# The Newton step of the reciprocal roots moves from VectorE to GpSimd, in a six-layer transformer kernel

## The chip, the core and the metric

One Trainium2 chip, of which the kernel uses one core. Five engines work side by side, each through its own list of instructions, and meet at semaphores: TensorE (PE in the profile; PEld are its weight loads), VectorE (DVE), ScalarE (ACT), GpSimd (POOL) and SyncE (SP). The metric is the time on the device of one execution in microseconds (us), of which a median of several runs is given.

## The reference, cut to what matters

The first part (a scan with phases) and the two outer layer normalisations are the same in both kernels and are left out here. The change lies in the second part, six layers of windowed attention and a gated feed-forward on 8 sequences of 512 tokens with 128 channels:

```python
def l2norm(t):
    return t / jnp.maximum(jnp.linalg.norm(t, axis=-1, keepdims=True), 1e-12)

def attn_layer(x, Wqkv, qs, ksc, Wo):
    q, k, v = jnp.split(x @ Wqkv, 3, -1)             # 16 heads of 64
    q = l2norm(q) * qs
    k = l2norm(k) * ksc
    q = q * cos * scale + rotate_half(q) * sin * scale
    k = k * cos * inv + rotate_half(k) * sin * inv
    out = local_attention(q, k, v)                   # windows of 32, a softmax over 64 keys
    return out @ Wo

def ffn_layer(x, g, bln, W1, b1, W2, b2):
    mu = x.mean(-1, keepdims=True)
    var = ((x - mu) ** 2).mean(-1, keepdims=True)
    xn = (x - mu) / jnp.sqrt(var + 1e-05) * g + bln
    a, gate = jnp.split(xn @ W1 + b1, 2, -1)
    return a * jax.nn.gelu(gate, approximate=False) @ W2 + b2

for i in range(DEPTH):                               # DEPTH = 6
    x = attn_layer(shift_tokens(x), ...) + x
    x = ffn_layer(shift_tokens(x), ...) + x
```

Two places need a reciprocal root: the norms of q and k (32 numbers a token: 16 heads each) and the standard deviation of the feed-forward's normalisation (one number a token).

## The kernel before, in words

`attention_layers` keeps the residual of all eight sequences in SBUF (`XT`). It works in tiles of 128 tokens, four tiles (t = 0 to 3) to a sequence, eight sequences to a layer, six layers: 192 tiles and 48 sequences. Each engine has its own function with a `body` for one sequence, written out by hand in the order in which this engine shall do it. Nothing plans the order at run time; `Event` semaphores connect the engines, each with a count per tile (`n`) or per sequence (`it`). Sequences 2 to 6 of a layer run in a loop in which the sequence's residual is addressed by a register; the other three of a layer (the first, the second and the last, which is called closing here when another layer follows) are written out with fixed addresses.

The tiles overlap. While tile n is projected, rotated and squared, tile n-1 is turned, scored and exponentiated, tile n-2 is mixed with the values, and tile n-3 is projected out. The feed-forward of the sequence before runs in tile 3 of the present one. What each engine does in one tile, by its lines:

- PE: turn_qk (L1310) of tile n-1, map_heads (L1347) of n-3, project(2) and project(3) (L1294 to L1296) of n, turn_qk again, scores (score(0), score(1): L1331, L1336) of n-1, mix_windows (L1318) of n-2, then project(0) and project(1) of tile n+1. In tile 3 it turns the normalised rows back (L1427) and does the feed-forward (L1364 to L1371). project(j) waits for ACT's square of the product that held its bank before.
- DVE: per quarter j of q and k two products with the rotation tables (L930, L932); the transposition of tile n-2's probabilities (L879) behind j = 1, once POOL has weighed them; sums of squares over each head (L943); the clamp of these sums (L956); add_attention (L890); then find_top(0) (L974), three Newton instructions (L980, L982, L984), find_top(1) (L974), the subtraction of the maximum (L1000), the sums of the exponentials (L1012) and their reciprocal (L1015). In tile 3 also norm_statistics (L896 to L907) behind j = 2, norm_scale (L913 to L919) behind j = 3, the low part of the normalised rows (L1006) and the gate's products (L993).
- ACT: squares (L1074), copies out of PSUM (L1081, L1085, L1093, L1113), staging of the next tile (L1064, L1067), exponentials (L1174), and `root`: Ln (L1118) and Exp with the scale -0.5 (L1120). In tile 3 it scales the feed-forward's rows (L1150), scales them again when they are turned (L1168), and does the gelu (L1099).
- POOL: in `prepare` the rotation's sums (L1235) for j = 0, 1, the low part of the next tile's input (L1227, stage_low), the sums for j = 2, 3, and then, once `inv` is there, four products of q and k with it (L1242); in `weigh` two products of the probabilities of tile n-1 with the reciprocal sums (L1250). The weighed probabilities are what DVE transposes in the next tile.

The root is made twice as exact by one Newton step, inv = y (1.5 - 0.5 x y y), where y is ACT's result and x the clamped sum. For q and k this reads in the DVE body:

```python
                    if cur:
                        wait(dve, rooted, n)
                        dve.scalar_tensor_tensor(out=h, in0=y, scalar=-0.5, in1=y, op0=ALU.mult, op1=ALU.mult).then_inc(norm_step.sem, 1)
                        wait(dve, norm_step, n, 1)
                        dve.tensor_tensor(h, h, x, ALU.mult).then_inc(norm_step.sem, 1)
                        wait(dve, norm_step, n, 2)
                        dve.scalar_tensor_tensor(out=y, in0=h, scalar=1.5, in1=y, op0=ALU.add, op1=ALU.mult).then_inc(norm_step.sem, 1)
                    if l1:
                        find_top(1)
```

## Time and profile before

| | |
|---|---|
| median of 3 runs | 3758.48 us (3757.07 to 3764.88) |
| profiled execution | 3763.28 us, its span 3761.5 us |
| mean granted clock of PE | 0.974 |
| instructions | 89445 |
| attention and feed-forward part | from about 413 us to 3720 us of the span |

The span runs from the first to the last instruction; some 2 us of the execution's time lie around it. A timeline row has the start, the duration, the engine, the line in the kernel, the operation, the tile written <- the tiles read, the size in partitions x elements, and how many instructions were merged; in brackets stands the idle time before it and whose work ended it. Two rows of one engine may overlap by about 0.1 us, since an instruction is entered before the one before it has drained. A row of the groups has after the bar the busy time, the mean of one in ns, and the idle time before them.

### The profile page before, as it was taken

The page shows a single profiled execution, that of the slowest core. Times are in us where ns is not written, and L with a number is a line of the kernel's source. Part 1 is how long each engine was busy: PE and PEld are TensorE (multiplying, and loading weights), DVE is VectorE, ACT ScalarE, POOL GpSimd, SP SyncE. Part 2 cuts the span into 40 slices and gives each one's busy share as a digit, 9 for nine tenths or more (in the row PEclk, how much of TensorE's full clock was granted, in tenths as well). Part 3 has the DMA queues.
Part 4 walks back from the last instruction along what each step waited for, and adds up shares of the span by engine and source line. Part 5 has one row for each costly group of instructions (what it writes and reads, how often), then busy time and mean ns, then how long its engine had stood idle before and what let it go on. Part 6 is the DMA issues. An engine that isn't in the chain of part 4 may idle for free. (4 is left out here: it accounts for less than half of the span.)

```text
span 3761.5 us, 89445 instructions
## 1 busy us (share of the span) xinstructions
PE 3344.8 (89%) x30146; PEld 2416.6 (64%) x30338; DVE 3340.9 (89%) x6733; ACT 2774.7 (74%) x5562; POOL 2330.7 (62%) x2188
## 2 busy tenths in 40 slices
PE   6888599998999998999998989998999998999995
PEld 2444466676666666766666767666667676666774
DVE  6997799999889999889999889999889998999994
ACT  5665478777778787777787777877777877777774
POOL 1222476676676766666766667666667676676671
PEclk9999799999999999999999999999999999999997
DMA  1000110000100000100000100000100000000000
GB/s 55 0 0 0 41 26 0 0 0 5 27 3 0 0 0 5 27 3 0 0 0 5 27 2 0 0 0 5 27 2 0 0 1 5 3 1 0 0 1 23
DMA packets 29152, 28.04 MB, mean 7 GB/s; under 512 B 8596, under 2 KB 26306, under 8 KB 27618
## 3 DMA queue, kind: packets, MB, share of 16 engines
q1 hardware_dynamic: 28898, 24.85, 2.6%
q8 instruction: 135, 2.21, 0.2%
q14 instruction: 119, 0.97, 0.1%
HBM read 22.75 MB, written 2.10 MB: 7 GB/s over the span
## 5 line engine op out<-in xcount | busy, mean ns | idle before, releaser
L1235 POOL TENSOR_TENSOR b_qk<-b_qk,b_other 128x512 f32<-128x512 f32 x768 | 967.4, 1281 | 226.6 <-DVE b_other L932 226.6
L1242 POOL TENSOR_TENSOR b_qk<-b_qk,b_inv 128x512 f32<-128x512 f32 x768 | 799.0, 1072 | 424.8 <-DVE b_inv L984 424.8
L1347 PE MATMUL b_mix<-b_y,b_wvo 128*128 128x128 f32 x6144 | 774.8, 280 | 40.4 <-ACT b_y L1093 40.4
L1347 PEld LDWEIGHTS b_mix<-b_y,b_wvo 128*128 128x128 f32 x6144 | 728.7, 195 | 74.6 <-ACT b_y L1093 74.6
L930 DVE TENSOR_TENSOR b_qk<-b_proj,b_table 128x512 f32<-128x512 f32 x768 | 524.7, 683 | 51.3 <-PE b_proj L1296 20.6
L1074 ACT ACTIVATE b_sq<-b_proj 128x512 f32<-128x512 f32 x768 | 447.1, 599 | 151.4 <-DVE b_other L932 145.5
L943 DVE TENSOR_REDUCE b_ss<-b_sq 128x8 f32<-128x512 f32 x768 | 487.0, 670 | 46.3 <-ACT b_sq L1074 31.4
L932 DVE TENSOR_TENSOR b_other<-b_proj,b_table 128x512 f32<-128x512 f32 x768 | 521.7, 679 | 0.0
L1085 ACT ACTIVATE b_kT<-b_turned 64x512 f32<-64x512 f32 x768 | 450.2, 586 | 4.6
L1336 PE MATMUL b_scores<-b_kT,b_qT 128*32 128x128 f32 x12288 | 415.2, 276 | 28.4 <-issue 0.7
L1310 PE MATMUL b_turned<-ident,b_qk 128*128 128x128 f32 x3072 | 418.0, 279 | 20.5 <-issue 12.4
L1250 POOL TENSOR_TENSOR b_prob<-b_prob,b_total 128x512 f32<-128x512 f32 x384 | 399.9, 1062 | 53.5 <-DVE b_total L1015 53.5
L1294 PE MATMUL b_proj<-b_w_hi,b_x_hi 128*128 128x512 f32 x768 | 372.9, 486 | 64.5 <-ACT b_sq L1074 37.3
L1174 ACT ACTIVATE b_prob<-b_prob 128x512 f32<-128x512 f32 x384 | 232.3, 631 | 262.8 <-DVE b_prob L1000 262.8
L1310 PEld LDWEIGHTS b_turned<-ident,b_qk 128*128 128x128 f32 x3072 | 357.5, 143 | 98.0 <-issue 32.1
L1318 PE MATMUL b_turned<-b_probT,b_keys 32*128 32x512 f32 x1536 | 381.2, 613 | 0.5 <-DVE XT L890 0.5
L1318 PE MATMUL b_mix<-b_probT,b_keys 32*128 32x512 f32 x1536 | 381.2, 613 | 0.0
L1336 PEld LDWEIGHTS b_scores<-b_kT,b_qT 128*32 128x32 f32 x12288 | 312.1, 109 | 104.6 <-issue 104.6
L1294 PEld LDWEIGHTS b_proj<-b_w_hi,b_x_hi 128*128 128x128 f32 x768 | 146.0, 190 | 299.8 <-issue 179.7
L1227 POOL TENSOR_TENSOR b_x_lo<-b_xs,b_x_hi 128x128 fp32r<-128x128 f32 x192 | 87.8, 457 | 384.6 <-ACT b_x_hi L1067 384.6
L1296 PE MATMUL b_proj<-b_w_hi,b_x_lo 128*128 128x512 f32 x768 | 307.4, 400 | 0.0
L1295 PE MATMUL b_proj<-b_w_lo,b_x_hi 128*128 128x512 f32 x768 | 306.8, 400 | 0.0
(206 smaller groups left out, 6133.8 us busy)
## 6 DMA issues: line engine op xcount, KB each, us to landing
b_wqk<-in_Wqkv_dram SPq DMA_DIRECT2D x6, 1024.0 KB, 5.2
b_wvT<-in_WvT_dram SPq DMA_DIRECT2D x6, 512.0 KB, 7.6
b_wo<-in_Wo_dram SPq DMA_DIRECT2D x6, 512.0 KB, 9.4
a_xin<-in_xT_dram SPq DMA_DIRECT2D x1, 2048.0 KB, 7.9
a_xtok<-in_x_dram SPq DMA_DIRECT2D x8, 256.0 KB, 6.7
out_dram<-c_tok SPq DMA_DIRECT2D x8, 256.0 KB, 2.3
b_wqk<-in_W_dram SPq DMA_DIRECT2D x6, 341.0 KB, 2.9
b_qk_scale<-in_qk_scale_dram SPq DMA_DIRECT2D x6, 128.0 KB, 5.2
```

The lines of the kernel that those rows point to most:

```text
L930: dve.tensor_tensor(qk[:, i, j, :].rearrange("p (h c d) -> p h c d", c=2, d=DH // 2), heads, cos, ALU.mult)
L932: dve.tensor_tensor(other[:, j, :].rearrange("p (h c d) -> p h c d", c=2, d=DH // 2), heads[:, :, ::-1, :], sin, ALU.mult).then_inc(rotate ...
L943: dve.tensor_reduce(ss[:, 8 * k:8 * k + 8], sq[:, k, :].rearrange("p (h d) -> p h d", d=DH), AX.X, ALU.add).then_inc(squares_summed.sem, 1)
L1074: act.activation(sq[:, j, :], proj[j % 2][:, :], ACT.Square).then_inc(squared.sem, 1)
L1085: cp = act.activation(kT[ch, o, pairs, h, WIN:], turned[j % 2][ch, :, :], ACT.Identity)
L1235: pool.tensor_tensor(qk[:, i, j, :], qk[:, i, j, :], other[:, j, :], ALU.add).then_inc(rope_summed.sem, 1)
L1242: pool.tensor_tensor(x, x, inv[:, i, 8 * j:8 * j + 8].unsqueeze(2).to_broadcast([P, 8, DH]), ALU.mult).then_inc(normed.sem, 1)
L1294: pe.matmul(proj[j % 2][:, :], x_hi[:, i, :], w_hi[:, cols], start=True, stop=False)
L1310: mm = pe.transpose(turned[j % 2][:, c, :], qk[:, (t - 1) % 2, j, P * c:P * c + P], ident[:, :])
L1318: mm = pe.matmul(windows[w].rearrange("p (h q) -> p h q", q=WIN), keys[q, (t - 2) % TILES, b, :], probT[q, :, b, :], start=(b == 0), stop= ...
L1336: mm = pe.matmul(scores[q, j, P * c:P * c + P].rearrange("p (n k) -> p n k", n=2), qT[:, 4 * j + c, q], kT[:, (t - 1) % 2, 4 * j + c, :, W ...
L1347: mm = pe.matmul(mix[:, 0, 0:P], wvo[:, 2 * c + h, :], y[:, c, h, :], start=(h == 0 and c == 0), stop=(h == 1 and c == PAIRS - 1))
```

## The change

ACT's Exp gets a bias of ln(2^(-1/3)), so that what it gives is z = s y with s = 2^(-1/3), s^3 = 0.5. Then (3 s^2 - x z^2) z is y (1.5 - 0.5 x y y). The constants 3 s^2, 0 and ln s are made once, in a tile `newton` of three columns. In the POOL body four products and differences per tile of q and k stand where its wait for the norm was, and six per sequence for the feed-forward stand ahead of the rotation's sum of j = 2 in tile 3; DVE keeps the clamp, and gets one wait, for the Newton step of the tile before, ahead of its first sum of squares. find_top(0) and find_top(1) follow each other directly now.

```diff
+        newton = sb("newton", [P, 3])
+        three, zero, shrunk = (newton[:, k:k + 1] for k in range(3))
+        shrink = 2.0 ** (-1.0 / 3.0)
...
-        norm_step = event("norm_step", 4)
+        norm_step = event("norm_step", 5)
...
-        f_norm_step, f_normed = event("f_norm_step", 8), event("f_normed")
+        f_norm_step, f_normed = event("f_norm_step", 10), event("f_normed")
...
+            for value, at in ((3.0 * shrink * shrink, three), (0.0, zero), (float(np.log(shrink)), shrunk)):
+                dve.memset(at, value)
...
-                    def norm_scale():
-
-                        v, y, h = ss[:, 32:], inv[:, i, 32:], half[:, 32:]
-                        wait(dve, f_rooted, it - 1)
-                        dve.scalar_tensor_tensor(out=h, in0=y, scalar=-0.5, in1=y, op0=ALU.mult, op1=ALU.mult).then_inc(f_norm_step.sem, 1)
-                        wait(dve, f_norm_step, it - 1, 4)
-                        dve.tensor_tensor(h, h, v, ALU.mult).then_inc(f_norm_step.sem, 1)
-                        wait(dve, f_norm_step, it - 1, 5)
-                        dve.scalar_tensor_tensor(out=y, in0=h, scalar=1.5, in1=y, op0=ALU.add, op1=ALU.mult).then_inc(f_norm_step.sem, 1)
-                        wait(dve, f_norm_step, it - 1, 6)
-                        dve.scalar_tensor_tensor(out=shift[:, :], in0=mv[:, :, 0], scalar=-1.0, in1=y,
-                                                 op0=ALU.mult, op1=ALU.mult).then_inc(f_norm_step.sem, 1)
...
                             if prev and t == 3 and j == 3:
                                 add_attention()
-                                norm_scale()
...
+                                if k == 0:
+                                    wait(dve, norm_step, n - 1)
                                 dve.tensor_reduce(ss[:, 8 * k:8 * k + 8], sq[:, k, :].rearrange("p (h d) -> p h d", d=DH),
...
                     if l1:
                         find_top(0)
-                    if cur:
-                        ...
-                    if l1:
                         find_top(1)
...
-                        act.activation(y, z, ACT.Exp, scale=-0.5).then_inc(ready.sem, 1)
+                        act.activation(y, z, ACT.Exp, bias=shrunk, scale=-0.5).then_inc(ready.sem, 1)
...
+                def norm_scale(i):
+
+                    v, y, h = ss[:, 32:], inv[:, i, 32:], half[:, 32:]
+                    wait(pool, f_rooted, it - 1)
+                    pool.tensor_tensor(h, y, y, ALU.mult).then_inc(f_norm_step.sem, 1)
+                    wait(pool, f_norm_step, it - 1, 4)
+                    pool.tensor_tensor(h, h, v, ALU.mult).then_inc(f_norm_step.sem, 1)
+                    wait(pool, f_norm_step, it - 1, 5)
+                    pool.tensor_tensor(h, h, three.to_broadcast([P, TILES]), ALU.subtract).then_inc(f_norm_step.sem, 1)
+                    wait(pool, f_norm_step, it - 1, 6)
+                    pool.tensor_tensor(h, h, y, ALU.mult).then_inc(f_norm_step.sem, 1)
+                    wait(pool, f_norm_step, it - 1, 7)
+                    pool.tensor_tensor(shift[:, :], mv[:, :, 0], h, ALU.mult).then_inc(f_norm_step.sem, 1)
+                    pool.tensor_tensor(y, zero.to_broadcast([P, TILES]), h, ALU.subtract).then_inc(f_norm_step.sem, 1)
+
                 def prepare(t, n, i):
 
                     for j in range(4):
+                        if prev and t == 3 and j == 2:
+                            norm_scale(i)
                         wait(pool, rotated, n, j)
                         pool.tensor_tensor(qk[:, i, j, :], qk[:, i, j, :], other[:, j, :], ALU.add).then_inc(rope_summed.sem, 1)
                         if j == 1 and (t < TILES - 1 or following is not None):
                             stage_low(t + 1)
+                    x, y, h = ss[:, 0:32], inv[:, i, 0:32], half[:, 0:32]
+                    wait(pool, rooted, n)
+                    pool.tensor_tensor(h, y, y, ALU.mult).then_inc(norm_step.sem, 1)
+                    wait(pool, norm_step, n, 1)
+                    pool.tensor_tensor(h, h, x, ALU.mult).then_inc(norm_step.sem, 1)
+                    wait(pool, norm_step, n, 2)
+                    pool.tensor_tensor(h, three.to_broadcast([P, 32]), h, ALU.subtract).then_inc(norm_step.sem, 1)
+                    wait(pool, norm_step, n, 3)
+                    pool.tensor_tensor(y, h, y, ALU.mult).then_inc(norm_step.sem, 1)
                     wait(pool, norm_step, n)
```

## Rows read from the trace of the kernel before

**Rows 1.** The page, part 1: engine, busy us, share, instructions.

```profile
PE 3344.8 (89%) x30146; PEld 2416.6 (64%) x30338; DVE 3340.9 (89%) x6733; ACT 2774.7 (74%) x5562; POOL 2330.7 (62%) x2188
```

**Rows 2.** DVE's timeline, tiles 1 and 2: start us, us, engine, line, operation.

```profile
1306.62 0.19 DVE L956 SCALAR_TENSOR_TENSOR b_ss<-b_ss 128x32 f32<-128x32 f32 x1
...
1307.64 0.18 DVE L980 SCALAR_TENSOR_TENSOR b_half<-b_inv 128x32 f32<-128x32 f32 x1
...
1308.09 0.19 DVE L984 SCALAR_TENSOR_TENSOR b_inv<-b_half,b_inv 128x32 f32<-128x32 f32 x1
...
1308.20 0.68 DVE L974 TENSOR_REDUCE b_top<-b_scores 128x8 f32<-128x512 f32 x1
...
1314.29 1.29 DVE L879 STREAM_TRANSPOSE b_probT<-b_prob 128x512 f32<-128x512 f32 x2
...
1320.59 0.19 DVE L956 SCALAR_TENSOR_TENSOR b_ss<-b_ss 128x32 f32<-128x32 f32 x1
```

**Rows 3.** Timelines of PE and its loads, tile 1; [idle before <- releaser].

```profile
1306.92 1.08 PE L1336 MATMUL b_scores<-b_kT,b_qT 128*32 128x128 f32 x32
...
1315.56 0.19 PEld L1294 LDWEIGHTS b_proj<-b_w_hi,b_x_hi 128*128 128x128 f32 x1 [0.51 <-ACT b_sq L1074]
```

**Rows 4.** Timelines of PE and DVE: a fixed-address sequence, then a tile 0.

```profile
1514.91 1.08 PE L1336 MATMUL b_scores<-b_kT,b_qT 128*32 128x128 f32 x32
...
1528.75 1.08 PE L1336 MATMUL b_scores<-b_kT,b_qT 128*32 128x128 f32 x32
...
1516.06 0.68 DVE L974 TENSOR_REDUCE b_top<-b_scores 128x8 f32<-128x512 f32 x1
...
1359.15 1.08 PE L1336 MATMUL b_scores<-b_kT,b_qT 128*32 128x128 f32 x32
...
1360.52 0.68 DVE L974 TENSOR_REDUCE b_top<-b_scores 128x8 f32<-128x512 f32 x1
```

**Rows 5.** Timelines of DVE, POOL and ACT in tile 3.

```profile
1334.96 0.65 DVE L913 SCALAR_TENSOR_TENSOR b_half<-b_inv 128x4 f32<-128x4 f32 x1
...
1335.65 1.20 DVE L915 TENSOR_TENSOR b_half<-b_half,b_ss 128x4 f32<-128x4 f32 x1
...
1337.16 1.27 DVE L943 TENSOR_REDUCE b_ss<-b_sq 128x8 f32<-128x512 f32 x2
...
1334.32 2.51 POOL L1235 TENSOR_TENSOR b_qk<-b_qk,b_other 128x512 f32<-128x512 f32 x2
...
1337.28 1.65 ACT L1150 ACTIVATE b_hid<-b_hid,b_shift,b_inv 128x128 f32<-128x128 f32 x4 [1.81 <-DVE b_shift L919]
```

**Rows 6.** The waits: total us, times, longest us.

```profile
PE b_turned L1427 <- ACT b_y L1093: 16.4, 46, 1.5
```

**Rows 7.** Groups by line and form: count, busy us, mean ns, idle before.

```profile
L1235 POOL TENSOR_TENSOR b_qk<-b_qk,b_other 128x512 f32<-128x512 f32 x768 | 967.4, 1281 | 226.6 <-DVE b_other L932 226.6
...
L1227 POOL TENSOR_TENSOR b_x_lo<-b_xs,b_x_hi 128x128 fp32r<-128x128 f32 x192 | 87.8, 457 | 384.6 <-ACT b_x_hi L1067 384.6
...
L917 DVE SCALAR_TENSOR_TENSOR b_inv<-b_half,b_inv 128x4 f32<-128x4 f32 x48 | 7.8, 162 | 1.6
...
L890 DVE TENSOR_TENSOR XT<-XT,b_mix 128x128 f32 x120 | 34.6, 288 | 2.3
```

**Rows 8.** Timelines of DVE and ACT, tile 3 of a closing sequence.

```profile
930.34 1.52 DVE L1006 TENSOR_TENSOR b_xn_lo<-b_hid,b_xn_hi 128x512 fp32r<-128x512 f32 x1
...
928.34 0.77 ACT L1168 ACTIVATE b_hid<-b_turned,b_vec 128x512 f32<-128x512 f32 x1
```

**Rows 9.** POOL's timeline, tiles 1 and 2.

```profile
1308.36 4.05 POOL L1242 TENSOR_TENSOR b_qk<-b_qk,b_inv 128x512 f32<-128x512 f32 x4 [1.66 <-DVE b_inv L984]
...
1312.36 2.04 POOL L1250 TENSOR_TENSOR b_prob<-b_prob,b_total 128x512 f32<-128x512 f32 x2
...
1317.71 0.46 POOL L1227 TENSOR_TENSOR b_x_lo<-b_xs,b_x_hi 128x128 fp32r<-128x128 f32 x1 [0.82 <-ACT b_x_hi L1067]
```

**Rows 10.** ACT's timeline, tile 1.

```profile
1307.17 0.23 ACT L1120 ACTIVATE b_inv<-b_log 128x32 f32<-128x32 f32 x1
```

More of the change, by code:

```diff
@@ L951, in body @@
                             norm_statistics()
-                            norm_scale()
                             add_attention()
-                    x, y, h = ss[:, 0:32], inv[:, i, 0:32], half[:, 0:32]
+                    x = ss[:, 0:32]
                     if cur:
@@ L977, in body @@
                         find_top(0)
-                    if cur:
-                        wait(dve, rooted, n)
-                        dve.scalar_tensor_tensor(out=h, in0=y, scalar=-0.5, in1=y, op0=ALU.mult, op1=ALU.mult).then_inc(norm_step.sem, 1)
-                        wait(dve, norm_step, n, 1)
-                        dve.tensor_tensor(h, h, x, ALU.mult).then_inc(norm_step.sem, 1)
-                        wait(dve, norm_step, n, 2)
-                        dve.scalar_tensor_tensor(out=y, in0=h, scalar=1.5, in1=y, op0=ALU.add, op1=ALU.mult).then_inc(norm_step.sem, 1)
-                    if l1:
                         find_top(1)
@@ L1220, in _ @@
                 pool.sem_inc(ev.sem, 2 * ev.per)
+            wait(pool, fixed_made, 0)
             def body(layer, it, s, before, older, first, new, ahead, following, second=False, closing=False):
@@ L1260, in body @@
                         prepare(t, n, i)
+                    elif prev and t == 3:
+                        norm_scale(i)
                     if l1:
```

## The prediction, made before the changed kernel ran

> **What bounds the kernel now.** I read the page first, then the waits inside one sequence, then the engines' timelines of one sequence side by side. The page gives PE and DVE 89% each [rows 1], so neither can be dismissed by its share, and every idle time has to be placed. The clamp of the squared sums (L956) marks a tile. In a sequence whose residual is addressed by a register, tile 1 starts at 1306.62 and tile 2 at 1320.59, 13.97 us apart, and DVE shows no idle time between [rows 2]. Read alone, that says "DVE bound, every us taken from DVE is a us". The PE timeline contradicts it. The second half of the scores, score(1), ends at 1306.92 + 1.08 = 1308.00, and find_top(1), the DVE reduction that needs it, starts at 1308.20: it has only 0.20 us of slack, though 0.56 us of Newton work (1307.64 to 1308.20) stands right before it [rows 2, 3]. In a sequence with fixed addresses score(1) comes every 1528.75 - 1514.91 = 13.84 us, ends at 1515.99, and find_top(1) starts at 1516.06: 0.07 us, as soon as PE lets it [rows 4]. So there is a loop through three engines: score(1) on PE, find_top(1) and the subtraction on DVE, exponentials and windows on ACT, the turns and projections on PE, which wait in each tile for ACT's square (0.51 us on the weight loads) [rows 3]. Its period is 13.84 us, and DVE's own list is only as long as it or 0.1 us longer.
>
> In tile 3 the normalisation of the feed-forward is the chain: DVE's four Newton instructions start at 1334.96, as soon as ACT's root is there, and the next instruction follows at 1337.16; ACT scales from 1337.28 after 1.81 us of waiting, and PE's turn back (L1427), behind ACT's scaling and two windows, waits 16.4 us in 46 sequences, 0.36 us each [rows 5, 6]. Two of the four instructions are not slow themselves: 128x4 took 0.65 and 1.20 us while POOL ran its rope sums (1334.32 to 1336.83), and each ended with one of these [rows 5]; the like instruction L917 takes 0.162 us [rows 7].
>
> **What the change removes from DVE.** In each of 192 tiles three instructions of 128x32, 0.56 us [rows 2]. In each of 48 sequences also four of 128x4, from 1334.96 to 1337.16 = 2.20 us [rows 5]. That is 192 x 0.56 + 48 x 2.20 = 213 us, 5.7% of the span. Little of it lies on the path:
> - Tiles 1 and 2 of a register-addressed sequence: find_top(1) can move forward by 0.20 - 0.07 = 0.13 us each, then it waits for PE. Tile 0: score(1) ends 1360.23, find_top(1) stands at 1360.52, 0.29 - 0.07 = 0.22 us [rows 4]. Together 0.48 us. Of 192 residual additions 120 are addressed by a register [rows 7], so there are 30 such sequences: 30 x 0.48 = 14.4 us. In the other 18 sequences: nothing.
> - Tile 3: PE has its own work up to the wait before L1427, so the turn back gains at most this wait, 16.4 us in all [rows 6], if the result comes from POOL at least 0.36 us earlier. Behind it follow ACT's scales, exponentials, table and gelu in ACT's order and then PE without a pause to score(1) of tile 0; all shift along.
> - Closing sequences (five, where DVE also splits the next layer's weights): here DVE is the late one. L1006 starts at 930.34 with no idle time of DVE before it, though ACT's half of it was ready at 928.34 + 0.77 = 929.11 [rows 8]. DVE arrives 2.20 + 0.56 us earlier, ACT some 0.3; L1006 moves to about 928.9, so 1.4 us, 5 x 1.4 = 7 us.
> Sum of the gains: 14.4 + 16.4 + 7 = 38 us.
>
> **What it adds on POOL.** Per tile four linked instructions of 128x32; per sequence six of 128x4, five steps deep. No row shows POOL at this size. The nearest are its 128x128 at 457 ns and its 128x512 at 1281 ns [rows 7]: a line through both has 2.15 ns an element and 182 ns fixed, so 0.25 us at 32 and 0.19 us at 4 elements. Between linked instructions I take the 0.08 us that pass between the end of DVE's last Newton instruction (1308.09 + 0.19) and POOL's start at 1308.36 [rows 2, 9]. So a link is 0.33 us and the four make X = 1.3 us; the six make N = 5 x 0.27 + 0.19 = 1.55 us. The bounds of a link: below, DVE's own 128x4 at 0.16 us and 0.04 us between two of DVE's (the three of 0.18 to 0.19 us span 0.64), 0.20 us [rows 2, 7]; above, POOL's 128x128 row taken whole with 0.08, 0.54 us. X lies between 0.8 and 2.2, N between 1.2 and 3.2. I take the line, since its end at 128 is the nearest row.
>
> The Trainium skill speaks against the move: GPSIMD Engine Reference, section "Performance versus the Vector engine", has a two-input elementwise operation about twice as long on GpSimd as on VectorE, and advises VectorE. An estimate from that page: twice DVE's 0.19 us and 0.08 us of link give 0.46 us a link and X = 1.8, which is the case of the slower rival below. The same page says that GpSimd and a VectorE instruction with two SBUF inputs contend; the two stretched instructions of rows 5 agree.
>
> **Does POOL's part become the path?** The new loop: from the clamp at 1306.62 to the root's end 1307.17 + 0.23 = 1307.40, 0.78 us; 0.08 to POOL; X; then from the first scaling at 1308.36 to the second weighing's end at 1312.36 + 2.04 = 1314.40, 6.04 us; 0.08; DVE's second transposition (1314.29 + 0.61) to the next clamp 1320.59, 5.69 us [rows 2, 9, 10]. Sum 12.67 + X = 13.97 us at X = 1.3: 0.13 us more than the loop through PE. It delays the clamp, not find_top(1): without Newton that could start 1307.64 - 1306.62 = 1.02 us behind the clamp and PE allows it 1.45 us behind, so 0.43 us of lateness is free. POOL's idle 0.82 us before the low part (L1227) takes up what reaches the rope sums [rows 9]. Up to X = 1.6 (0.40 us a link) the ordinary tiles keep their gain. In tile 3 POOL starts at 1335.0 and has N = 1.55 done at 1336.55, 0.7 us ahead of today's 1337.28; 0.36 is needed. The rope sums of j = 2, 3 are queued behind it and end near 1339.1; the scaling starts near 1340.4, and what waits for it (PE's turns of the next tile, after the feed-forward) has microseconds. The added wait of L943 for the previous tile's Newton work is met long before. The clamp may meet a rope sum and wait up to 1.2 us for it, in tile 3 alone, where ACT is busy scaling until 1338.2. ACT's bias operand is put at nothing, since L1150, with a bias and a scale from tiles, is one ACT instruction like the others. The three memsets stand outside the loops.
>
> Sum: 3763.3 (the profiled execution, span 3761.5) - 38 = 3725 us; the median of the runs shown is 4.8 us lower, 3758.5, which gives 3720.5. The gains of tiles 0 to 2 rest on slacks of a tenth of a us against modelled ends of matmuls; I round to 3722.
>
> **The rivals.**
> - Slower: POOL's small instructions. From 0.43 us a link on, N passes today's 2.3 us and tile 2's clamp comes over 0.43 us late. At 0.46 us, somewhat past half-way from my 0.33 to the upper bound of 0.54 (X = 1.8): loop 14.5 us, find_top(1) of tile 2 late by 0.2 us, the transposition of tile 3 by 1.3 us, of which between nothing and all reaches ACT's root (I take 0.4 us, a third, since the statistics stand before it and ACT is itself busy); N = 2.6, 0.3 us late. 0.9 us less the 0.2 us of tile 0 is 0.7 us x 48 = 34 us: 3792. At the upper bound about 2.3 us a sequence, 3870. For it: nothing shows such an instruction on POOL, and each adds an own start. Against: both rows fit 0.18 us fixed. Chance 0.22.
> - No change: POOL is between (0.37 to 0.43 us a link), or PE's score signal leaves nothing in the tiles and tile 3's gain is lost to the clamp behind a rope sum: 3751 to 3766, chance 0.16.
> - DVE is the bound after all, since PE's waits for ACT close up when DVE runs ahead: 192 x 0.56 + 16 = 123 us less, 3636 us. Against it stands the 0.07 us between score and reduction [rows 4]. Chance 0.07.
> - That the change doesn't do what it says: DVE's three and four instructions vanish by the code, so only the place of the work can differ; no chance of its own.
>
> **How the numbers follow.** Forecast (gain between 8 and 70 us, the links under 0.37 us) 0.55; rivals 0.22, 0.16, 0.07. What a measurement of this kernel can tell from no change is 0.2%, 7.5 us. Faster 0.62, same 0.16, slower 0.22. Its own range is 3695 to 3750; the range for 8 in 10 leaves out the full DVE gain and the worse half of the slower rival: 3690 to 3800.
>
> **What would show it.** After: DVE busy down by some 210 us, with new idle time before L974's second reduction released by PE's scores (some 0.4 us a tile) and before L879 released by POOL. POOL's new lines at 0.25 us and 0.19 us. Tile period in both kinds of sequence near 13.84. L1150 starting 0.7 us earlier, PE's wait before L1427 gone. It is wrong if a POOL link measures over 0.43 us, or if tiles fall below 13.7 us, which would mean PE's loop was not closed.

## The result, and the profile after

| | before | after |
|---|---|---|
| median | 3761.68 us (3757.07 to 3765.23) | 3714.74 us (3712.69 to 3720.80) |
| profiled execution | 3763.28 us | 3715.55 us |
| span of it | 3761.5 us | 3713.7 us |
| granted clock of PE | 0.974 | 0.974 |

The ratio is 0.9876, with a 95% interval from 0.9859 to 0.9893: 47 us faster by the medians, 47.7 us by the profiled executions. The forecast had 38 us and the sign; the chain it gave held, with the term of tile 3 too small and the sequences at a layer's edge only partly foreseen.

The profile's page of after, first its span, then part 1 (engine, busy us, share of the span, instructions):

```profile
span 3713.7 us, 90975 instructions
PE 3344.6 (90%) x30338; PEld 2419.5 (65%) x30338; DVE 3160.5 (85%) x5968; ACT 2801.9 (75%) x5562; POOL 2579.8 (69%) x3244
```

Against [rows 1] DVE's busy time falls by 180 us and POOL's rises by 249 us, while the span falls by 48 us. Three quarters of what DVE lost became idle time.

DVE's timeline over two tiles of a register-addressed sequence (start us, duration us, engine, line, operation; in brackets the idle time before it and whose work ended it), then the end of PE's score(1):

```profile
1293.04 0.19 DVE L948 SCALAR_TENSOR_TENSOR b_ss<-b_ss 128x32 f32<-128x32 f32 x1
...
1294.48 0.69 DVE L966 TENSOR_REDUCE b_top<-b_scores 128x8 f32<-128x512 f32 x1 [0.34 <-PE b_scores L1350]
...
1300.59 1.44 DVE L884 STREAM_TRANSPOSE b_probT<-b_prob 128x512 f32<-128x512 f32 x2
...
1306.97 0.19 DVE L948 SCALAR_TENSOR_TENSOR b_ss<-b_ss 128x32 f32<-128x32 f32 x1
...
1308.33 0.69 DVE L966 TENSOR_REDUCE b_top<-b_scores 128x8 f32<-128x512 f32 x1 [0.27 <-PE b_scores L1350]
...
1345.94 0.69 DVE L966 TENSOR_REDUCE b_top<-b_scores 128x8 f32<-128x512 f32 x1 [0.21 <-PE b_scores L1350]
...
1307.18 1.08 PE L1350 MATMUL b_scores<-b_kT,b_qT 128*32 128x128 f32 x32
```

The two clamps are those of tiles 1 and 2, the reduction at 1345.94 is that of the next tile 0. This is the picture forecast for [rows 2 to 4]. In tile 2 PE's score(1) ends at 1307.18 + 1.08 = 1308.26 and find_top(1) (L966 now) starts 0.07 us later, in a sequence of the kind in which it stood 0.20 us behind before; tile 0 waits for PE as well, 0.21 us. From one find_top(1) to the next pass 1308.33 - 1294.48 = 13.85 us; the forecast had 13.84. From clamp to clamp pass 1306.97 - 1293.04 = 13.93 us; the loop through POOL was put at 13.97. The clamp (L948) comes 1.36 us ahead of the reduction that PE sets in the second tile and 1.44 us ahead in the first, so it does drift towards it, and tile 3 gives the time back. The second bound shows in the transpositions: the two take 1.44 us where they took 1.29 us [rows 2], since the second waits a little for POOL.

POOL's timeline in tile 2 of this sequence:

```profile
1307.85 0.24 POOL L1243 TENSOR_TENSOR b_half<-b_inv 128x32 f32<-128x32 f32 x1 [0.86 <-ACT b_inv L1104]
1308.17 0.25 POOL L1245 TENSOR_TENSOR b_half<-b_half,b_ss 128x32 f32<-128x32 f32 x1
1308.50 0.24 POOL L1247 TENSOR_TENSOR b_half<-b_newton,b_half 128x32 f32<-128x32 f32 x1
...
1309.15 4.05 POOL L1254 TENSOR_TENSOR b_qk<-b_qk,b_inv 128x512 f32<-128x512 f32 x4
```

Starts are 0.32 to 0.33 us apart, and the four take 1309.15 - 1307.85 = 1.30 us: the forecast's X. By the groups of instructions over the whole span (after the bar busy us and the mean of one in ns, then the idle time before them) the small ones of POOL and the root's Exp on ACT read:

```profile
L1245 POOL TENSOR_TENSOR b_half<-b_half,b_ss 128x32 f32<-128x32 f32 x192 | 50.8, 264 | 15.0
L1223 POOL TENSOR_TENSOR b_half<-b_half,b_ss 128x4 f32<-128x4 f32 x48 | 9.8, 204 | 3.8
L1104 ACT ACTIVATE b_inv<-b_log,b_newton 128x32 f32<-128x32 f32 x192 | 61.8, 322 | 6.3
```

The line through two large shapes had said 0.25 and 0.19 us for the first two, and the gap of 15.0/192 = 0.08 us was right too. The third row is a miss: the bias was put at nothing and costs 322 - 230 = 92 ns against [rows 10].

The waits (total us, how many, the longest):

```profile
DVE b_xn_lo L990 <- ACT b_hid L1152: 144.2, 48, 6.5
ACT b_hid L1134 <- POOL b_inv L1230: 50.4, 48, 1.6
DVE b_top L966 <- PE b_scores L1350: 46.6, 140, 0.6
PE b_turned L1441 <- ACT b_y L1077: 1.3, 1, 1.3
```

PE's wait before the turn back, 16.4 us in 46 sequences [rows 6], is 1.3 us in one. DVE now waits for the scores 140 times, 0.33 us each (0.4 was forecast), and 144 us for ACT's second scaling. In the order as it stands, DVE's idle time lies where it can't be used. The wait that the forecast named ahead of the transposition (L884 now) is small, 4.7 us in 13.

**Where the 47.7 us are.** I added up the times from find_top(1) of tile 0 to that of the next sequence over DVE's timeline: the 30 sequences of the loop fall from 1987.6 to 1959.3 us (0.94 us each), the five closing ones from 378.3 to 367.7, the second ones of the layers from 417.3 to 409.6, the first ones rise from 361.9 to 363.0. That is 28.3 + 10.6 + 7.7 - 1.1 = 45.5 us; the rest is in the last sequence and at the two ends of the span. The loop figure comes back within 0.3 us in another execution (r_after, the last experiment); those of the three sequences at a layer's edge don't. There the closing ones are only 6.6 us less than before, the second ones 4.6, the first ones 0.2, and the profiled span is 3723.2 us, 38.3 us under before. So 28 us are firm. The rest is 19.5 us by the one pair of profiles and 9.8 by the other, and the clock of TensorE has a part in it, as the last experiment shows.

### The profile page after: what moved, and what is told of

It is laid out like the page before. It is cut to its first block and busy times, and to the rows that moved or that the text cites. A ratio compares the mean times of both kernels' runs of the same rounds, so it can differ in the third digit from the quotient of the medians.

```text
span 3713.7 us, 90975 instructions
## 1 busy us (share of the span) xinstructions
PE 3344.6 (90%) x30338; PEld 2419.5 (65%) x30338; DVE 3160.5 (85%) x5968; ACT 2801.9 (75%) x5562; POOL 2579.8 (69%) x3244
## 5 line engine op out<-in xcount | busy, mean ns | idle before, releaser
L936 DVE TENSOR_REDUCE b_ss<-b_sq 128x8 f32<-128x512 f32 x768 | 489.0, 671 | 38.3 <-ACT b_sq L1058 31.0
L1324 PE MATMUL b_turned<-ident,b_qk 128*128 128x128 f32 x3072 | 412.0, 278 | 20.5 <-issue 12.7
L1324 PEld LDWEIGHTS b_turned<-ident,b_qk 128*128 128x128 f32 x3072 | 367.3, 144 | 80.6 <-issue 17.3
```

The costliest lines, as they stand in the source:

```text
L936: dve.tensor_reduce(ss[:, 8 * k:8 * k + 8], sq[:, k, :].rearrange("p (h d) -> p h d", d=DH), AX.X, ALU.add).then_inc(squares_summed.sem, 1)
L1324: mm = pe.transpose(turned[j % 2][:, c, :], qk[:, (t - 1) % 2, j, P * c:P * c + P], ident[:, :])
```

## The experiments

The theory is that of the forecast: in tiles 0 to 2 find_top(1) moves forward until PE's scores stop it, tile 3 gains PE's wait, and POOL's four links fit into a free lateness of the clamp. The rivals: DVE is the bound and 0.33 us a tile are still to be had there; the gain comes from something else that the change brings along (the bias, the freed order of DVE); and POOL's length costs more than the sum says. e_fill, e_link1 and e_link2 add instructions whose results nobody uses; no kernel leaves work out. Each experiment was measured together with before, whose median was 3761.5 to 3764.7 us on these occasions; so a distance to after is given by the medians and, where it matters, also by the ratios to before, after's being 0.9876.

**The bias alone (e_bias).** Before, with the bias on ACT's Exp and DVE's Newton constants fitted to it:

```diff
-    dve.scalar_tensor_tensor(out=h, in0=y, scalar=-0.5, in1=y, ...)
+    dve.scalar_tensor_tensor(out=h, in0=y, scalar=-1.0, in1=y, ...)
...
-    dve.scalar_tensor_tensor(out=y, in0=h, scalar=1.5, in1=y, ...)
+    dve.scalar_tensor_tensor(out=y, in0=h, scalar=3.0 * shrink * shrink, in1=y, ...)
...
-    act.activation(y, z, ACT.Exp, scale=-0.5)
+    act.activation(y, z, ACT.Exp, bias=shrunk, scale=-0.5)
```

> The kernel before with ACT's Exp given the bias and VectorE's Newton instructions given the constants -1 and 3 s^2: all work stays on VectorE, so only the bias operand is priced. In the changed kernel L1104 takes 0.32 us with the bias where L1120 took 0.23. Theory (loop through PE): 0.09 us per root is absorbed in the tiles, since the root ends 0.24 us before VectorE takes it, and in tile 3 since VectorE waits there for GpSimd's rope sum; only ACT's own chain in tile 3 gets 0.09 to 0.18 us longer: 0 to +9 us against the kernel before. Rival (each engine's busy time counts): 240 x 0.09 = +22 us.

Measured: 3771.51 us against 3764.18 of before beside it, ratio 1.0020 (1.0007 to 1.0033), so the bias costs 7 us there (3 to 12), not the 22 us of its busy time. Its row is the same as in after:

```profile
L1123 ACT ACTIVATE b_inv<-b_log,b_newton 128x32 f32<-128x32 f32 x192 | 61.8, 322 | 6.3
```

The loop's sequences take 1990.8 us, 3.2 us more than before. Some 22 us were added to ACT (192 of 92 ns and 48 of 91 ns at 128x4) and 7 reached the end. The loop's 3.2 us are all in tile 3: from find_top(1) of tile 2 to that of tile 3 pass 17.84 us where before had 17.75, while the other steps stay within 0.01 us, and PE's turn back starts 0.08 us later. The root that counts is that of the feed-forward, which is ahead of DVE's Newton step, ACT's scaling and PE's turn back. An operand that looked free sits in a chain.

**Each half alone (e_qk, e_norm).** e_qk moves only the step of q and k to POOL, e_norm only that of the feed-forward; each has the bias, and the half that stays on DVE has the constants of e_bias. The edits are the two halves of the diff shown ahead.

```diff
# e_qk, POOL body, behind the rotation's sums; DVE's three are gone
+    wait(pool, rooted, n)
+    pool.tensor_tensor(h, y, y, ALU.mult).then_inc(norm_step.sem, 1)
+    ...
# e_norm, POOL body, ahead of the sum of j = 2 in tile 3; DVE's four are gone
+    if prev and t == 3 and j == 2:
+        norm_scale(i)
```

> Only the Newton step of q and k moves to GpSimd, that of the feed-forward's norm stays on VectorE. Theory: the gain is the slack between score(1) and find_top(1), 0.11 + 0.11 + 0.21 us in 30 sequences, 13 us, and VectorE's 0.56 us in five closing sequences, 3 us: 16 us less than before. PE's wait ahead of its turn back in tile 3 stays. Rival (VectorE's busy time counts in proportion): 108 of 213 us moved, so half of the 47 us of the whole change, 24 us less. Rival (VectorE is the bound): 108 us less.

> Only the Newton step of the feed-forward's norm moves to GpSimd, that of q and k stays on VectorE. Theory: PE's turn back in tile 3 stands 0.5 us earlier against its loop, 48 x 0.5 = 25 us, and the closing sequences gain 1 us each: 30 us less than before; the tiles 0 to 2 stay at their periods of before (13.95 us). Rival (VectorE's busy time counts in proportion): 23 us less; the two parts alone cannot be told by this run's time, but by the tile periods and by the wait ahead of PE's turn back.

Measured: e_qk 3751.21 us (ratio 0.9965, 0.9953 to 0.9978), 13 us less, so the rival in proportion (24 us) is out; e_norm 3744.75 us (0.9950, 0.9933 to 0.9966), 19 us less (13 to 25). That misses the 30 us expected, and the rival's 23 us are inside the interval; as the expectation says, the periods and PE's wait have to tell. In e_norm find_top(1) comes 13.97 and 13.96 us after that of the tile before in tiles 1 and 2, as in before (13.97, 13.96), and PE's wait ahead of its turn back is down to one. e_qk has 13.86 and 13.84 us, as after, and keeps PE's wait. The waits, the first two of e_qk, the third of e_norm:

```profile
DVE b_top L981 <- PE b_scores L1346: 46.8, 140, 0.7
PE b_turned L1437 <- ACT b_y L1092: 20.5, 45, 1.9
PE b_turned L1438 <- ACT b_y L1083: 1.3, 1, 1.3
```

In the loop the parts add up: against e_bias e_qk takes 12.7 us less and e_norm 19.2, and 3.2 - 12.7 - 19.2 = -28.7 us against before, where the full change has -28.3. Per sequence of the loop that is 0.42 us for tiles 0 to 2 and 0.64 us for tile 3.

In the closing sequences they don't add up: e_qk takes 0.4 us more than before in the five together, e_norm 2.0 us less, the full change 10.6 us less. That the halves fall short of the whole holds with r_after's 6.6 us too. Part of it goes with TensorE's clock: in e_norm as in before it is at half for 10 us in each of the five, in after for less (last experiment). e_norm's DVE timeline in tile 3 of the first closing sequence:

```profile
922.73 0.31 DVE L970 SCALAR_TENSOR_TENSOR b_half<-b_inv 128x32 f32<-128x32 f32 x1 [1.70 <-ACT b_inv L1110]
...
923.41 0.68 DVE L964 TENSOR_REDUCE b_top<-b_scores 128x8 f32<-128x512 f32 x1
...
927.27 1.52 DVE L996 TENSOR_TENSOR b_xn_lo<-b_hid,b_xn_hi 128x512 fp32r<-128x512 f32 x1
```

DVE, relieved of the feed-forward's step, reaches the step of q and k before ACT has its root, which is queued behind the scaling, and stands 1.70 us with everything behind it waiting too. Over the kernel this wait is 79.3 us in 48 sequences. Take the step of q and k away as well, and DVE does the reductions and the weights' split in that time. In after the same place reads

```profile
898.65 0.69 DVE L966 TENSOR_REDUCE b_top<-b_scores 128x8 f32<-128x512 f32 x1 [0.35 <-PE b_scores L1350]
...
921.16 0.69 DVE L853 TENSOR_TENSOR b_w_lo<-b_wqk,b_w_hi 128x512 fp32r<-128x512 f32 x1
924.04 1.24 DVE L990 TENSOR_TENSOR b_xn_lo<-b_hid,b_xn_hi 128x512 fp32r<-128x512 f32 x1 [2.19 <-ACT b_hid L1152]
...
931.89 0.75 DVE L977 SCALAR_TENSOR_TENSOR b_hid<-b_scores,b_vec,b_hid 85x512 f32<-85x512 f32 x1 [0.31 <-ACT b_hid L1083]
```

and in before

```profile
904.38 0.68 DVE L974 TENSOR_REDUCE b_top<-b_scores 128x8 f32<-128x512 f32 x1
...
939.28 0.75 DVE L993 SCALAR_TENSOR_TENSOR b_hid<-b_scores,b_vec,b_hid 85x512 f32<-85x512 f32 x1 [1.38 <-ACT b_hid L1099]
```

Counted from the first row of each, find_top(1) of the tile before, the low part (L1006 of before [rows 8], L990 of after) ends at 27.48 us before and 26.63 us after, and the gate's last product starts at 34.90 and 33.24 us. DVE isn't the late one any more: it waits 2.19 us for ACT.

What the closing sequences gain from both halves together isn't followed to its end. In e_norm the low part starts 25.27 us after find_top(1) of the tile before, as early as in after (25.39); but it takes 1.52 us there and 1.24 us here, and find_top(1) of tile 3 comes 21.41 us behind that of tile 2, in after 20.15. How far each of these two moves the last product of the gate, beside the clock, is not measured.

**DVE a little longer (e_fill).** After, with a memset of 0.2 us on DVE between the two find_top:

```diff
+                        dve.memset(filler[:, 0:170], 0.0)
                         find_top(1)
```

> The changed kernel with a memset of 170 columns (about 0.2 us) on VectorE between find_top(0) and find_top(1), where the Newton step stood. It adds about 38 us of busy time to VectorE. Theory: VectorE waits there 0.27 to 0.34 us for PE's scores in the tiles 0 to 2 and has microseconds in tile 3, so 0 to +3 us against the changed kernel. Rival (VectorE bounds the changed kernel again, since PE's loop follows it): +38 us.

Measured: 3715.88 us, ratio 0.9868 (0.9844 to 0.9892) against before beside it, as after; the loop's sequences 1959.5 us against 1959.3. The wait for the scores took up the work:

```profile
L971 DVE MEMSET b_filler<- 128x170 f32 x192 | 38.4, 200 | 0.0
DVE b_top L967 <- PE b_scores L1352: 15.7, 70, 0.5
```

38.4 us more of DVE cost nothing. The rival in which DVE is the bound falls.

**Is the bias paid in after as well (e_x4)?** After without the bias; the clamp gives four times the sum instead, so that ACT's root comes out halved, and the constant is 3:

```diff
-    dve.scalar_tensor_tensor(out=x, in0=x, scalar=1e-24, in1=x, op0=ALU.max, op1=ALU.max)
+    dve.tensor_scalar(x, x, 1e-24, 4.0, ALU.max, ALU.mult)
...
-    act.activation(y, z, ACT.Exp, bias=shrunk, scale=-0.5)
+    act.activation(y, z, ACT.Exp, scale=-0.5)
```

> The changed kernel without the bias: the clamp gives 4 max(x, 1e-24) in one tensor_scalar, so that ACT's root is 0.5 y and (3 - x z z) z is the same number exactly. L1104 should fall from 0.32 to 0.23 us. Theory: GpSimd's loop gets 0.09 us shorter, which is not the bound in a tile, and tile 3 is held by PE ahead of its turn back: 0 to 5 us less than the changed kernel. Rival (ACT's busy time counts): 240 x 0.09 = 22 us less.

Measured: 3718.18 us (ratio 0.9878, 0.9860 to 0.9897), the loop 1959.3 us, no gain, although the row is down to that of before:

```profile
L1104 ACT ACTIVATE b_inv<-b_log 128x32 f32<-128x32 f32 x192 | 44.1, 229 | 6.1
```

So the same 0.09 us that cost 3.2 us in the loop of before are free in the loop of after. The runs agree with this reading: from clamp to clamp tile 1 falls from 13.93 to 13.84 us, but PE's loop of 13.85 us holds the tile; and in tile 3 PE no longer waits for what stands behind the root.

**Use the new idle time (e_sub0, e_subweigh, e_combo).** In after DVE waits for score(1) with the subtraction of the first half ready to be done. e_sub0 puts it there. e_subweigh also has POOL weigh the probabilities ahead of the fourth product with the norm, which shortens the loop through POOL. e_combo is e_subweigh without the bias.

```diff
# e_sub0, DVE body
                     if l1:
                         find_top(0)
+                        wait(dve, top_found, n - 1, 0)
+                        wait(dve, p_turned, n - 2)
+                        dve.tensor_tensor(half_heads(prob, 0), s3[0], wide(top, 0), ALU.subtract).then_inc(subtracted.sem, 1)
                         find_top(1)
# e_subweigh, in addition, POOL's products with the norm
+                    for p, j in enumerate(TURNS):
+                        if p == 3 and weigh:
+                            weigh(n)
```

> The changed kernel with VectorE's subtraction of the first half of the maxima put ahead of find_top(1), into the 0.27 to 0.34 us that VectorE now waits there. Theory: the loop score(1) - find_top(1) - subtraction - exponential - squares - PE gets up to 0.3 us shorter, but GpSimd's loop (13.93 us from clamp to clamp, just above PE's 13.85) then holds tiles 1 and 2, so only the step out of tile 0 and the last one before tile 3 gain: 0.3 to 0.6 us a sequence, 15 to 30 us less than the changed kernel. If PE were the bound by its own busy time and not by the loop: 0. If only the loop through PE counted: 0.9 us a sequence, 43 us.

> The same with GpSimd's two weighings put ahead of the fourth product with the norm, which takes 1.0 us out of GpSimd's loop (clamp, root, Newton step, products, weighing, VectorE's transposition, clamp). Theory: now PE's loop and VectorE's list set all three steps: about 0.3 us each, 0.9 us a sequence, 43 us less than the changed kernel, and 15 us or more less than e_sub0. If GpSimd's loop didn't matter: the same as e_sub0.

> All three together: no bias, first subtraction ahead of find_top(1), weighings ahead of the fourth product. Theory: as e_subweigh, 43 us less than the changed kernel, and up to 5 us more from the bias.

Measured: e_sub0 3713.20 us (0.9862), 2 us under after by the medians and 5 by the ratios, where 15 to 30 were expected; its loop takes 1953.3 us, 6.0 less than after's. e_subweigh 3686.45 us (0.9792, 0.9776 to 0.9808), 28 us under after (32 by the ratios) where 43 were expected, and 78 under before; its loop takes 1945.9 us. e_combo 3691.50 us (0.9805), loop 1945.8 us: nothing more from the bias. The waits of the two, first of e_sub0, then of e_subweigh:

```profile
DVE b_probT L884 <- POOL b_prob L1265: 20.6, 94, 1.3
```

```profile
DVE b_probT L884 <- POOL b_prob L1267: 1.4, 2, 1.3
DVE b_top L966 <- PE b_scores L1355: 3.2, 7, 0.5
```

e_sub0 makes the exponentials start earlier and the path through PE shorter: the step from tile 0 to tile 1 falls from 13.86 to 13.67 us. But from the clamp of tile 1 to that of tile 2 the time stays at 13.91 us: that is the loop through POOL, 0.07 us longer than PE's was. It is the near second bound that the forecast put at 13.97. Once POOL weighs first, the tile falls to 13.66 us, and e_subweigh's DVE timeline has no idle time over 0.15 us left:

```profile
1283.13 0.19 DVE L948 SCALAR_TENSOR_TENSOR b_ss<-b_ss 128x32 f32<-128x32 f32 x1
...
1283.55 0.68 DVE L966 TENSOR_REDUCE b_top<-b_scores 128x8 f32<-128x512 f32 x1
1284.27 0.69 DVE L972 TENSOR_TENSOR b_prob<-b_scores,b_top 128x512 f32<-128x512 f32 x1
1284.88 0.68 DVE L966 TENSOR_REDUCE b_top<-b_scores 128x8 f32<-128x512 f32 x1
...
1296.80 0.19 DVE L948 SCALAR_TENSOR_TENSOR b_ss<-b_ss 128x32 f32<-128x32 f32 x1
```

1296.80 - 1283.13 = 13.67 us is now DVE's own list in this order. Three bounds lie within 0.3 us: DVE's list (13.67), PE's loop (13.85) and POOL's (13.93). The weighings were not put first without the moved subtraction. PE's loop, at 13.85 us, should then allow almost nothing, but no run shows it, so the 28 us are shown for both moves together and 27 us for the second on top of the first (3713.20 to 3686.45).

**A longer POOL (e_link1, e_link2).** After with one and two linked products more in the step of q and k, four links made five and six:

```diff
# e_link1; e_link2 has two such
+    pool.tensor_tensor(half[:, 0:32], y, y, ALU.mult).then_inc(norm_step.sem, 1)
+    wait(pool, norm_step, n, 1)
     pool.tensor_tensor(h, y, y, ALU.mult).then_inc(norm_step.sem, 1)
```

> The changed kernel with one more linked product of 128x32 on GpSimd ahead of the Newton step of q and k (0.33 us a tile, 63 us of GpSimd's time). Theory: GpSimd's loop goes from 13.93 to 14.26 us and VectorE's clamp comes later, but VectorE's idle 0.27 to 0.34 us ahead of find_top(1) takes that up; tile 2 is the only one that may be 0.05 to 0.1 us late: 0 to +5 us against the changed kernel. Rival (GpSimd is on the path in every tile): +63 us.

> The same with two more links (0.66 us). Theory: the clamp of tile 1 is 0.2 us late, that of tile 2 0.8 us, over the 0.3 us of slack: about 0.5 us a sequence, 10 to 40 us more than the changed kernel, and more than twice the cost of one link. Rival (GpSimd is on the path in every tile): +127 us. Rival (GpSimd has 31% idle, so nothing): 0.

Measured: e_link1 3731.26 us (0.9905, 0.9888 to 0.9922), 16.5 us above after by the medians and 11 by the ratios; e_link2 3752.92 us (0.9960, 0.9946 to 0.9975), 38 us above it (32 by the ratios). The rivals with +63 and +127 us, and the one with 0, are out. The loop of the kernel does what the theory has: +3 us with one link, +22 us (0.7 us a sequence) with two. DVE's timeline of e_link2 in a tile 1 shows the bound:

```profile
1306.36 0.19 DVE L948 SCALAR_TENSOR_TENSOR b_ss<-b_ss 128x32 f32<-128x32 f32 x1
...
1314.33 0.71 DVE L884 STREAM_TRANSPOSE b_probT<-b_prob 128x512 f32<-128x512 f32 x1 [0.42 <-POOL b_prob L1266]
1315.25 0.71 DVE L884 STREAM_TRANSPOSE b_probT<-b_prob 128x512 f32<-128x512 f32 x1 [0.22 <-POOL b_prob L1266]
1320.90 0.19 DVE L948 SCALAR_TENSOR_TENSOR b_ss<-b_ss 128x32 f32<-128x32 f32 x1
```

1320.90 - 1306.36 = 14.54 us, 0.61 us above after for two links of 0.33 us. The first is free in the loop, the second is not, as a free lateness of about 0.4 us has it. The 16.5 us of e_link1, however, are over the 0 to 5 expected, and mostly outside the loop: 3 us of them are in it.

**Does that excess come back (r_after, r_link1)?** Both kernels again, unchanged, beside each other.

> The changed kernel once more, beside e_link1 on one chip, to see which part of a difference of their times comes back. In the first profiles the 30 sequences of the inner loop took 1959.3 us here and 1962.2 us with one more link, but the closing sequences and those behind a loop's entry 367.7 and 409.6 us here against 373.9 and 416.2. If that is the spread of those sequences from one execution to the next, they change here by some us while the 1959 stays within 0.5 us; if the program fixes it, they come back within 1 us.

> The kernel with one more link once more. Theory (the loop through GpSimd costs 0.1 us a sequence): the inner loop's sequences come back at 1962 us, 3 us over the changed kernel; the rest of the 16 us that the first run was slower by comes from the sequences at the layers' edges, and either comes back (a property of the program) or not (spread).

Measured: r_after 3717.91 us (0.9876), r_link1 3733.70 us (0.9913): 16 us apart again by the medians, 10.0 us by the profiled spans. The loop takes 1959.1 and 1962.1 us, the closing sequences 371.7 and 376.2, the second ones 412.7 and 416.3. So the edges differ by several us between executions of one kernel (r_after's closing ones 4 us longer than in the first profile, its profiled span 3723.2 us), but a distance between the two kernels came back. In the two pairs of profiles POOL's link costs 6 and 5 us in the closing sequences and 7 and 4 us in the second ones, which the sum of tiles doesn't see. I have no experiment that says by which instruction. That a longer hold of POOL meets DVE's split of the weights would be a guess, and e_link2 speaks against it: with two links its closing sequences take 367.4 us, as short as after's 367.7.

What goes with the scatter is TensorE's granted clock. Of its two levels, 2.4 and 1.2 GHz, the sequences of the loop have the higher one throughout, in every run; at a layer's edge it falls for some us. Here are whole closing sequences, from find_top(1) of tile 0 to the next, of before, after and r_after (from and to, us, busy us of each engine with its instructions, then PEclk, the mean granted clock, then the DMA's share and GB/s):

```profile
876.68:952.58 75.90, 66.04 (x608) 49.14 (x616) 70.35 (x137) 52.77 (x108) 47.97 (x44) 0.93 0.02 6
1411.26:1485.23 73.97, 65.16 (x612) 48.68 (x616) 66.35 (x120) 53.43 (x108) 53.66 (x66) 0.95 0.02 6
1417.71:1494.46 76.75, 67.38 (x608) 51.30 (x616) 66.29 (x120) 53.54 (x108) 53.62 (x67) 0.91 0.02 6
```

The last two are the same sequence of the same program. In after, r_after, e_fill and e_x4 the closing sequences with 3.4 us at half clock take 72.5 us, with 6.8 us 72.7 to 74.2, with 13.7 us 76.5 to 76.8; before has 10.2 us in all five, and 75.4 to 75.9 us. So each 3.4 us at half clock go with about 1.4 us, and an estimate for after at the 10.2 us of before is 75.1 us: of the 10.6 us that its five closing sequences gained, some 2 to 3 are left at an equal clock. The times at half clock are worked out from the mean clock and the length, 75.90 us at a mean of 0.93 for the first row. PE had waited 2.7 us for ACT's square just before the first fall in before, and 3.1 us in after; whether the moved waits change how long the clock is low, no run separates. The links do cost something at an equal clock: with 64.7 us at half clock in the first, second and closing sequences together, e_link1 takes 1151.7 us in them and r_after 1146.1.

## Why the prediction was right

- **PE's scores stop DVE in tiles 0 to 2: right.** Slacks of 0.22, 0.13 and 0.13 us were to go in the 30 sequences of the loop, 14.4 us. e_qk against e_bias has 12.7 us in the loop, 0.42 against 0.48 a sequence; find_top(1) waits in 140 tiles and starts 0.07 us behind the matmul.
- **Tile 3: right in place, too small.** The term took the wait of 0.36 us as all there was. The experiments give 0.53 (e_norm against before) to 0.64 us (against e_bias) a sequence of the loop. Read more closely, the rows had it. PE in tile 3 of before:

```profile
1339.46 0.40 PE L1295 MATMUL b_proj<-b_w_lo,b_x_hi 128*128 128x512 f32 x1
1339.70 0.40 PE L1296 MATMUL b_proj<-b_w_hi,b_x_lo 128*128 128x512 f32 x1
1340.42 0.63 PE L1427 MATMUL b_turned<-ident,b_hid 128*128 128x128 f32 x4 [0.33 <-ACT b_y L1093]
```

and of after:

```profile
1325.86 0.39 PE L1310 MATMUL b_proj<-b_w_hi,b_x_lo 128*128 128x512 f32 x1
1326.09 0.62 PE L1441 MATMUL b_turned<-ident,b_hid 128*128 128x128 f32 x4
```

  A matmul row lasts 0.40 us, but the next one starts 0.23 us later. The idle time is counted from the row's end, so a wait of 0.33 us delayed the start by 1340.42 - 1339.70 - 0.23 = 0.49 us. Taken so over the 46 sequences with a projection right ahead of the turn back, the delay is 22.2 us in before, 25.9 in e_bias and 0.1 in after: 22 us in place of 16.4, up to 6 of the 10 us by which the sum fell short.
- **Closing sequences: 7 us forecast on top of tile 3's 0.34 us each, 8.7 in all; 10.6 measured and 6.6 in r_after, partly another way.** The mechanism was right (DVE was late and now waits 2.19 us for ACT), but the low part came only 0.6 us earlier in the one shown, not 1.4, since ACT had not finished. The last of the gate gained 1.7 us. That it takes both halves at once was not foreseen. Since these sequences scatter by 4 us between profiles, the sum of them is good to about that, and at an equal clock only an estimated 2 to 3 us of it remain.
- **The other edges: not foreseen, and open.** By the forecast the second sequences of the layers gain 2 us (tile 3 alone) and the first ones 1.7; measured were 7.7 and -1.1, in r_after 4.6 and 0.2. So the loop fell short by 3.6 us (28.3 against 24.7), and the other 6 us of the shortfall lie in places that come out otherwise in another execution. The forecast has no term for TensorE's clock, by which these places differ for the most part; that r_after's span comes out at just the 38 us of the forecast is chance.
- **POOL's price: right.** 0.33 us a link and X = 1.30 us. In tile 3 the step of the feed-forward took what was forecast, 1.55 us:

```profile
1321.28 0.20 POOL L1221 TENSOR_TENSOR b_half<-b_inv 128x4 f32<-128x4 f32 x1 [0.72 <-ACT b_inv L1104]
...
1322.84 1.65 ACT L1134 ACTIVATE b_hid<-b_hid,b_shift,b_inv 128x128 f32<-128x128 f32 x4 [1.08 <-POOL b_inv L1230]
```

  From L1221 to ACT's scaling pass 1.56 us, where DVE had needed 1337.28 - 1334.96 = 2.32 us [rows 5]; against find_top(1) of tile 2 the scaling starts 0.6 us earlier (0.7 was forecast). The slower rival needed 0.43 us a link and is out. GPSIMD Engine Reference of the Trainium skill, "Performance versus the Vector engine", speaks of twice VectorE's time for such an operation; at 128x32 the rows have 0.26 us against 0.19 us on DVE [rows 2], 1.4 times. An estimate from that section's ratio would have given X = 1.8 us. Here the size hardly counts: from 4 to 32 elements the rows go from 0.20 to 0.25 us on POOL and from 0.16 to 0.19 us on DVE.
- **The loop through POOL: 13.97 us forecast, 13.93 measured**, and it decides only once PE's is shortened (e_sub0) or it is itself lengthened (e_link2). The sum left out the bias, 0.09 us, so the rest of it was 0.13 us too long.
- **The bias: wrong.** It was argued from an instruction that already had tile operands to one that had none. ScalarE: Activation LUTs of the Trainium skill, section "What ACT_TABLE_LOAD costs", gives about 93 ns for each pointer operand; the rows have 322 - 230 = 92 ns, so the trace agrees. On ACT the rows have 22 us more; e_bias shows 7 us of it at the end of before and e_x4 none in after, so the forecast wasn't hurt.
- **DVE's busy time: down 180 us, not 210.** The instructions that went had rows of 210 us (from 54.4 us of L915 down to 7.8 us of L919), and all of DVE's rows added up fall by just that, 3694.2 to 3484.2 us. The profile's busy time counts what overlaps once, and that is the whole 30 us: in a tile, the first and the last of the three rows each overlapped a reduction by 0.08 us [rows 2].
- **No change and "DVE is the bound after all": out**, the second by e_fill. Had it been so, the tile would have come down to 13.97 - 0.56 = 13.4 us. Where DVE is the bound, in e_subweigh, the tile stands at 13.67 us, since that order has two more dependent pairs: a subtraction starts 0.04 us after the end of the reduction that it needs, the independent reduction behind it 0.08 us before the subtraction's end, which is 0.24 us for the two.

## What to carry to other kernels

Price a move between engines by the first wait that stops it (here 0.13 us of slack a tile out of 0.56 us of work), and look for the second loop that comes within 0.1 us of the first: here filling DVE's idle time paid 2 to 6 us until POOL's order was changed too, then 28 us. And compare stretches at the same granted clock: at a layer's edge one and the same sequence took 2.8 us longer where it was lower. Take a wait of PE as the distance between starts less the usual distance, not as the idle time in brackets. And price an operand that changes from an immediate to a tile: the same 0.09 us cost 7 us in one order of the work and nothing that could be seen in the other.

## What the hardware showed that I had not expected

- A bias from a tile costs ACT 92 ns an instruction at 128x32 (230 to 322 ns) and also at 128x4 (206 ns in e_x4, 297 ns in after).
- A two-input operation on POOL takes 0.20 us at 128x4 and 0.25 us at 128x32, with 0.08 us between linked ones, against 0.19 us (128x32) and 0.16 us (128x4) on DVE [rows 2, 7]: short as they are, POOL is only 0.04 to 0.07 us behind. Where DVE has two SBUF operands and POOL is busy, POOL's own small ones stretch too; this is its row in the closing sequence, beside DVE's L853 at 921.16:

```profile
921.30 0.67 POOL L1245 TENSOR_TENSOR b_half<-b_half,b_ss 128x32 f32<-128x32 f32 x1
```

- The converse of [rows 5]: the feed-forward's low part, a DVE instruction with two SBUF inputs, took 1123 ns in the mean before and 907 ns after. It meets one of POOL's 128x512 products in 47 of 48 cases in both, but later in its course, and so is held for less: most take 1.08 us before and 0.80 to 0.90 us after. The one that meets none takes 0.69 us in both.
- The three sequences at a layer's edge differ by up to 4 us in the sum of a kind between executions of one kernel whose loop repeats within 0.3 us, and for the most part they differ by how long TensorE's granted clock is at half: one closing sequence took 73.97 us at a mean of 0.95 and 76.75 us at 0.91. Among the 43 executions of before beside the experiments the fastest, 3755.5 us, had 0.977 and the slowest, 3775.4 us, 0.970.
